# Kernel-feature attention scored a pair of heads at a time, from the two halves of the partitions

### Which function is being tuned?

```python
xn = x * d ** (-0.25)
u = jnp.einsum('bhnd,md->bhnm', xn, proj)
diag = 0.5 * jnp.sum(jnp.square(xn), axis=-1, keepdims=True)
if is_query:
    stab = jnp.max(u, axis=-1, keepdims=True)
else:
    stab = jnp.max(u, axis=(-2, -1), keepdims=True)
return ratio * (jnp.exp(u - diag - stab) + EPS)
...
k_sum = jnp.sum(k_p, axis=-2)
d_inv = 1.0 / jnp.einsum('bhnm,bhm->bhn', q_p, k_sum)
ctx = jnp.einsum('bhnm,bhnd->bhmd', k_p, qkv)
attn = jnp.einsum('bhnm,bhmd,bhn->bhnd', q_p, ctx, d_inv)
```

### What does the change do?

The heads are written out as Python loops. Scores are made a pair of heads at a time: each head's matmul contracts only the 64 partitions of its half, straight from the feature tensor, and the two heads write different PSUM banks. The five score groups of the next pair stand before every second turned group of the current pair. The two peaks of a pair are turned, reduced and spread together, before the last turned group of the pair. The copies to `htp` and `VF` are gone, and the exponentials of four heads are kept in place of two.

```diff
@@ tensor @@
+                def score(p, g):
+
+                    if p > 0:
+                        pe.wait_ge(s["q"], 2 * G5 * p + 2 * g)
+                    elif g >= 2:
+                        pe.wait_ge(s["q"], 2 * (g - 1))
+                    for t in (2 * g, 2 * g + 1):
+                        for i in range(2):
+                            half = slice(DH0 * i, DH0 * (i + 1))
+                            mm = pe.matmul(U(score_bank(p, g, i))[:, t % 2, :], k.FT[half, p, t * PT:(t + 1) * PT],
+                                           k.proj[half, i, :], start=True, stop=True)
+                    mm.then_inc(s["u"], 1)
+
+                def turn_peaks(p):
+                    pe.wait_ge(s["peak"], 2 * p + 2)
+                    for i in range(2):
+                        mm = pe.transpose(PEAKS[:, i, :], pk[:, i:i + 1], k.ident[0:PT, 0:PT])
+                    mm.then_inc(s["peakT"], 1)
...
+                for g in range(G5):
+                    score(0, g)
+                turn_peaks(0)
+                for p in range(PAIRS):
+                    pe.wait_ge(s["q"], 2 * G5 * (p + 1))
+                    for i in range(2):
+                        h = 2 * p + i
                         for g in range(G5):
-                            if not (last and j == 3):
-                                score(h + 1, (j + 1) % 4, g) if j < 3 else score_next(h + 1, g)
-                            turn_q(h, j, g)
...
+                            if p < PAIRS - 1 and (G5 * i + g) % 2 == 0:
+                                score(p + 1, (G5 * i + g) // 2)
+                            if p < PAIRS - 1 and i == 1 and g == G5 - 1:
+                                turn_peaks(p + 1)
+                            turn_q(h, g)
+                            if i == 0 and g == 0:
+                                spread_tops(p)
+                            if h >= 1 and g == 0:
                                 turn_context(h - 1)
...
+                            if h >= 1 and g == 1:
+                                pe.wait_ge(s["shift"], p + 1)
+                                attend(h - 1)
+                            if h >= 1 and g == 2:
                                 turn_output(h - 1)
...
+                        context(h)
@@ scalar @@
+                for p in range(PAIRS):
+                    for i in range(2):
+                        h = 2 * p + i
                         for g in range(G5):
...
+                            keep_turned(h, g)
+                            if h >= 1 and g == 0:
+                                keep_context(h - 1)
+                            if p < PAIRS - 1 and (G5 * i + g) % 2 == 0:
+                                exps(p + 1, (G5 * i + g) // 2)
                             if g == 1:
...
+                                decay(h)
+                            if h >= 1 and g == 1:
                                 keep_output(h - 1)
...
+                        store_context(h)
@@ vector @@
+                def biases(p, g):
+                    dve.wait_ge(s["u"], G5 * p + g + 1)
+                    for i in range(2):
+                        h = 2 * p + i
+                        rm = RM[:, place(h), 2 * g:2 * g + 2]
+                        dve.tensor_reduce(rm, U(score_bank(p, g, i)), AX.X, ALU.max).then_inc(s["max"], 1)
...
+                        if g == G5 - 1:
+                            dve.reduce_max(pk[:, i:i + 1], RM[:, place(h), :], AX.X).then_inc(s["peak"], 1)
...
+                for p in range(PAIRS):
+                    dve.wait_ge(s["q"], 2 * G5 * (p + 1))
+                    for i in range(2):
+                        h = 2 * p + i
                         for g in range(G5):
...
+                            if p < PAIRS - 1 and (G5 * i + g) % 2 == 0:
+                                biases(p + 1, (G5 * i + g) // 2)
+                            if i == 0 and g == 0:
+                                shift(p)
                             if g >= 2:
...
+                                keys(h, g - 2)
+                        if p < PAIRS - 1 and i == 1:
+                            top(p + 1)
+                        if h >= 1:
                             finish(h - 1)
```

More of the change, by code:

```diff
@@ L1106, in favor @@
 def favor(nc, k, a, background=None):
-    names = ("loaded", "copied", "u", "max", "bias", "peak", "peakT", "top", "spread", "shift", "decay", "q", "kp",
-             "turned", "qt", "vf", "ctx", "ct", "ctT", "cx", "ot", "otT", "num", "rden", "tmp", "added", "proj", "projT", "sq", "eps")
+    names = ("u", "max", "bias", "peak", "peakT", "top", "spread", "shift", "decay", "q", "kp", "turned", "qt", "ctx", "ct",
+             "ctT", "cx", "ot", "otT", "num", "rden", "tmp", "added", "eps")
     s = {n: k.sem(f"fav_{n}") for n in names}
-    SC = SC0
+    SC, G5, PAIRS = SC0, NT // 2, HEADS0 // 2
     with ExitStack() as ctx:
         sb = lambda n, sh: ctx.enter_context(nc.sbuf_tensor(n, sh, F32))
[L1114 to L1119, removed]
+        QE, KP, QT = sb("fav_QE", [PT, 4, NT, M0]), sb("fav_KP", [PT, NT, M0]), sb("fav_QT", [128, 2, 2, N])
+        CT1, OT, CX, eps = sb("fav_CT", [DH0 + 1, M0]), sb("fav_OT", [DH0 + 1, N]), sb("fav_CX", [128, 2, DH0 + 1]), sb("fav_eps", [128, 1])
+        RM, NB, SK = sb("fav_RM", [PT, 4, NT]), sb("fav_NB", [PT, 4, NT]), sb("fav_SK", [PT, NT])
+        pk, g1, NK = sb("fav_pk", [PT, 2]), sb("fav_g1", [1, 2]), sb("fav_NK", [PT, 2])
         RD, TM = sb("fav_RD", [PT, NT]), sb("fav_TM", [PT, NT, DH0])
-        U = k.PS[0:PT, 0:2, :].rearrange("p b (c m) -> p b c m", c=2)
+        U = lambda bank: k.PS[0:PT, bank, :].rearrange("p (c m) -> p c m", c=2)
         NUM = k.PS[0:PT, 4:6, 0:5 * (DH0 + 1)].rearrange("p b (c m) -> p b c m", c=5)
@@ L1125, in favor @@
         OUT = lambda b, n: k.PS[0:DH0 + 1, 4 + b, 0:n] if b < 2 else k.PS[0:DH0 + 1, 7, 256:256 + n]
+        PEAKS = k.PS[0:1, 7, 0:256].rearrange("p (a n) -> p a n", a=2)[:, :, 0:PT]
+        TOP = k.PS[0:PT, 7, 254:256]
+        place = lambda h: h % 4
+        score_bank = lambda p, g, i: (2 * (g % 2) if p == 0 else 0) + i
         with nc.Block() as block:
-            QUADS = HEADS0 // 4
-            G5 = NT // 2
             if background is not None:
@@ L1143, in _ @@
             def _(pe):
-                def turn_q(h, j, g):
-                    pe.wait_ge(s["q"], G5 * h + (g + 3))
-                    pe.wait_ge(s["qt"], G5 * h + (g + 1))
+                def score(p, g):
[9 more added lines that the diff above has]
+                    mm.then_inc(s["u"], 1)
@@ new lines, in turn_peaks, with spread_tops, turn_q @@
+                def turn_peaks(p):
[3 more added lines that the diff above has]
+                    mm.then_inc(s["peakT"], 1)
+                def spread_tops(p):
+                    pe.wait_ge(s["top"], p + 1)
+                    pe.matmul(TOP, k.ones[0:1, 0:PT], g1[:], start=True, stop=True).then_inc(s["spread"], 1)
+                def turn_q(h, g):
+                    n = G5 * h + g
+                    if n >= 2:
+                        pe.wait_ge(s["qt"], n - 1)
@@ L1147, in turn_q @@
                     for m in range(2):
                         for i in range(2):
-                            mm = pe.transpose(k.PS[:, 2 + (5 * j + g) % 2, (2 * m + i) * PT:(2 * m + i + 1) * PT],
-                                              QE[:, j % 2, 2 * g + i, m * 128:(m + 1) * 128], k.ident[0:PT, 0:PT])
+                            mm = pe.transpose(k.PS[:, 2 + n % 2, (2 * m + i) * PT:(2 * m + i + 1) * PT],
+                                              QE[:, place(h), 2 * g + i, m * 128:(m + 1) * 128], k.ident[0:PT, 0:PT])
@@ L1151, in turn_q, with context, turn_context @@
                     mm.then_inc(s["turned"], 1)
-                def turn_context(p):
-                    pe.wait_ge(s["ct"], p + 1)
+                def context(h):
+                    for t in range(NT):
+                        if t in (0, 4, 7):
+                            pe.wait_ge(s["kp"], G5 * h + {0: 3, 4: 4, 7: 5}[t])
+                        mm = pe.matmul(CTX, k.HV[:, t, h, :], KP[:, t, :], start=(t == 0), stop=(t == NT - 1))
+                    mm.then_inc(s["ctx"], 1)
+                def turn_context(h):
+                    pe.wait_ge(s["ct"], h + 1)
@@ L1156, in turn_context, with attend @@
                     for m in range(2):
-                        mm = pe.transpose(CTXT[:, m, :], CT1[:, m * 128:(m + 1) * 128],
-                                          k.ident[0:DH0 + 1, 0:DH0 + 1])
+                        mm = pe.transpose(CTXT[:, m, :], CT1[:, m * 128:(m + 1) * 128], k.ident[0:DH0 + 1, 0:DH0 + 1])
                     mm.then_inc(s["ctT"], 1)
[L1161 to L1165, removed]
+                def attend(h):
+                    pe.wait_ge(s["cx"], h + 1)
+                    pe.wait_ge(s["qt"], G5 * (h + 1))
+                    if h >= 1:
+                        pe.wait_ge(s["tmp"], h)
@@ L1166, in attend, with turn_output @@
```

(171 more changed lines are left out.)

### What did one profiled run look like?

How to read it: one execution, slowest core, us unless ns; L and a number is a source line. 1 busy time by engine, 2 the same in 40 slices (tenths; PEclk the granted TensorE clock), 3 DMA queues, 4 the chain that set the end, 5 groups by cost and what they waited for, 6 DMA issues and landing times. The chain is left out here.

```text
span 1974.5 us, 19157 instructions
## 1 busy us (share of the span) xinstructions
PE 1678.2 (85%) x6394; PEld 1016.9 (52%) x6395; DVE 971.7 (49%) x1933; ACT 643.2 (33%) x1195; POOL 381.5 (19%) x321
## 2 busy tenths in 40 slices
PE   4969999698999993999971999997978874878598
PEld 2646666455655552666641665554642222655364
DVE  6735554899971223112116211133868886656232
ACT  2545554653321110211111340011417763432121
POOL 0677773000000001344420001200000000000354
PEclk9989999799999995999995999998988895789799
DMA  5210000200303326444428200003000000035654
GB/s 149 48 33 2 2 2 4 64 1 4 75 22 115 115 76 215 126 123 125 131 80 217 81 0 0 1 0 112 0 0 1 0 1 11 3 125 156 177 175 127
DMA packets 89382, 133.41 MB, mean 68 GB/s; under 512 B 49072, under 2 KB 61336, under 8 KB 89052
## 3 DMA queue, kind: packets, MB, share of 16 engines
q1 hardware_dynamic: 54390, 84.73, 14.9%
q0 software_dynamic: 34912, 47.66, 9.3%
HBM read 101.80 MB, written 34.03 MB: 69 GB/s over the span
## 5 line engine op out<-in xcount | busy, mean ns | idle before, releaser
L477 POOL DMA_INDIRECT edge_list<-KEY,EPOS x160 | 196.7, 1229 | 114.8 <-issue 57.2
L1818 POOL DMA_INDIRECT moe_ring<-normal_rows,LT x40 | 48.5, 1213 | 661.5 <-DVE LT L1761 614.4
L1880 PE MATMUL PS<-moe_W,moe_ring 128*125 x480 | 166.5, 498 | 3.0 <-ACT moe_ring L1942 3.0
L1902 PE MATMUL PS<-moe_W,moe_ring 128*125 x480 | 161.7, 487 | 2.1 <-ACT moe_ring L1952 2.1
L2582 PE MATMUL PS<-lin_W,FT_layer 128*125 128x384 f32 x480 | 157.0, 491 | 5.0 <-PEq L2463 2.5
L544 PE MATMUL PS<-dst_hot,src_hot 125*125 125x500 bf16 (+1 forms) x630 | 125.8, 359 | 20.2 <-DVE dst_hot L672 20.2
L1011 PE MATMUL PS<-XN_layer,gcn_block 125*125 125x384 f32 x400 | 134.8, 494 | 0.0
L2582 PEld LDWEIGHTS PS<-lin_W,FT_layer 128*125 128x125 f32 x480 | 90.7, 189 | 71.3 <-issue 4.9
L1880 PEld LDWEIGHTS PS<-moe_W,moe_ring 128*125 128x125 f32 x480 | 89.1, 193 | 60.6 <-issue 8.6
L2309 PE MATMUL PS<-FT_layer,hx 125*65 125x500 f32 (+1 forms) x240 | 102.4, 573 | 19.8 <-DVE FT_layer L2258 11.2
L2000 DVE TENSOR_TENSOR moe_ring<-PS,moe_ring 125x768 f32<-125x768 f32 x40 | 38.3, 958 | 160.8 <-PE PS L1902 160.8
(11 more groups left out here) (355 smaller groups left out, 2815.3 us busy)
## 6 DMA issues: line engine op xcount, KB each, us to landing
moe_W<-in_L_ffn_w_fc SPq DMA_DIRECT2D x8, 1152.0 KB, 7.5
moe_W<-in_L_ffn_w_proj SPq DMA_DIRECT2D x8, 1152.0 KB, 13.9
moe_W<-in_L_ffn_W SPq DMA_DIRECT2D x8, 1152.0 KB, 10.4
lin_W<-in_L_mix_w_qkv SPq DMA_DIRECT2D x3, 2304.0 KB, 19.6
normal_rows<-moe_rt_Z SPq DMA_DIRECT2D x20, 336.0 KB
moe_sum_YG<-y_rows SPq DMA_DIRECT2D x10, 672.0 KB
X<-in_x SPq DMA_DIRECT2D x5, 672.0 KB
gcn_features<-open_HS SPq DMA_DIRECT2D x5, 672.0 KB
```

What stands on the lines that cost most here:

```text
L477: pool.indirect_dma_start(out=k.edge_list, out_offset=bass.IndirectOffsetOnAxis(ap=k.EPOS[:, c:c + 1], axis=0), in_=k.KEY[:, c:c + 1], in_ ...
L1880: mm = pe.matmul(k.PS[0:PT, 2 + j % 2, 0:F0], XT[:, c, :], W1[:, bass.ds(e, 1), c, :].rearrange("p o n -> p (o n)"), start=(c == 0), stop= ...
L1902: mm = pe.matmul(k.PS[0:PT, 5 + h, 0:HALF], GT[:, c, :], W2[:, bass.ds(e, 1), c, h * HALF:(h + 1) * HALF].rearrange("p o n -> p (o n)"), s ...
```

### How fast was the old version?

| | us |
|---|---|
| median of three runs | 1970.54 |
| lowest, highest | 1965.4, 1972.57 |
| the profiled execution, its own time | 1976.34 |
| its span in the trace | 1974.5 |

### What was predicted before the run?

TensorE, busy 48.77 of 50 us, was taken to set the attention's pace. Losses of 26 to 27 us against gains of 25 left about 2 us slower, changeovers perhaps adding a few: 1974 us, range 1960 to 1992.

### Faster or slower?

Change in run time: +0.3%.

The changed kernel takes 1976.88 us (median of 20 runs, 1967.8 to 1982.54), against 1970.51 us of the kernel before (20 runs, 1965.4 to 1977.67). The ratio is 1.003, with a 95% interval of 1.0019 to 1.0041: slower by about 6 us. The profiled execution took 1978.46 us, its span is 1976.7 us.

The account below looks back on a forecast made before the run.

Parts of the forecast that it names:

- near tie: Whole kernel: losses of 26 to 27 us against gains of 25, about 2 us slower; within 0.5% had chance 0.52.
- The gain on the scores: Attention loop on TensorE: 47.9 us of one-head groups become 25 two-head groups, gaining 24 us side by side, else 4.
- changeovers: Small changeover times in the attention could add a few us to the loss.
- The new waits: TensorE waits in the pairs: 4.2 us a pair, 21 over five pairs, about 2 more in the last pair.
- the forecast's strongest rival: Halves overlap fully, work moving up absorbs half the waits: 1959 us; faster by over 0.5% had chance 0.20.
- The opening: Start of the attention: two heads are scored before anything can be turned, costing about 3.5 us.
- spreads: Peaks of a pair: one spread fewer per pair may save about 1 us.
- the copies to `htp` and `VF` buy nothing: Dropped copies in the attention: no gain, since ScalarE and VectorE have room.

### Why was the prediction right, and what it had not seen?

The forecast was 1974 us, with a range of 1960 to 1992 us, and no change beyond 0.5% as the likeliest; measured were 1976.88 us, 0.3% more than before. The direction, the range and the rough balance of gain and loss hold. But the near tie came out by luck: the measured balance holds a term that the forecast did not have, the clock, and losses smaller than it forecast.

**The main cause of the slower time: TensorE's clock.** In the kernel before the granted clock is at its upper level all through the attention. In the changed kernel it falls to the lower level, half, in the opening and in four of five pairs of the traced execution. A fall costs 2.3 us a pair (37.1 us against 34.8 us of the pair that had none), and the opening's costs 5 us: 14 us together. With TensorE kept at work by useless matmuls in the same waits the clock stayed up, the stage went from 235.2 to 221.2 us, and the kernel took 1968.4 us against 1976.9 us. (The kernel gained less than the stage because a later stage with unchanged code ran 7.8 us longer in that trace, at a lower clock; why is open.) With only the opening filled it took 1970.6 us. The falls inside the pairs set in behind the wait of 0.98 us for the copies of the output, in the half-partition scores that follow it or right after them. The same order with scores over all partitions had the same waits and no fall, and the half-partition scores in an order without that wait had none either: the falls came where both met. What makes the chip drop the clock there stays open.

**The gain on the scores** was put at 24 us if the two halves run side by side (0.95 us a group of two heads). They do, but a group takes 1.06 us, so 55 x 0.87 - 25 x 1.06 = 21.4 us. Contracted over all partitions, one head after the other, a group takes 1.77 us and the kernel 1986.3 us: without the halves the new order loses 16.5 us to the kernel before. The Trainium skill (TensorEngine Tiling (Array Packing), section Overview) says that contractions of 64 or fewer rows can be up to twice as fast when the array is split; this trace agrees, with 1.77 / 1.06 = 1.7. Not all of it is won: the operation before such a group takes 0.10 us longer to the group's start (the output transposes 1.24 us, against 1.14 us before scores over all partitions), and the turned group behind it about 0.05 us longer. An estimate from these numbers, four such starts and five such ends a pair (the third group's start lies in a wait), is 3.2 us over five pairs, the few us that the forecast allowed for changeovers.

**The new waits** were named rightly and put a little too long, 4.2 us a pair. In a pair at the upper clock they are 1.35 us for the peaks (forecast 1.8), 0.72 for the third score group (0.8), 0.98 for the output copies (1.1) and 0.34 for the shift (0.5): 3.4 us, 17 over five pairs. An order that puts the scores made during a pair's second head before its first and third turned group, in place of its second and fourth, removes the wait for the copies and that for the peaks, and with them the falls, and brought 1958.5 us. That is the time of the forecast's strongest rival (1959 us, half of the waits gone by work that moves up), but it took another order to get there.

**The opening** was to cost 3.5 us more, because two heads must be scored before anything can be turned. With the clock up it costs 0.6 us: the first turned group then begins 13.5 us into the stage, against 12.9 us before the change. In the changed kernel as it stands it begins after 15.0 us, and the rest of the first head runs at half the clock.

**The sum** without the clock is thus a small gain. On one side stand 21.4 us of scores and 1.8 us of spreads (six fewer at 0.30 us), and a gain that the forecast left out: in the kernel before TensorE stood idle for 0.29 us before the output product of ten heads, 2.9 us.

```profile
208.82 4.38 PE L1168 MATMUL PS<-fav_QT,fav_CX 128*65 128x500 f32 x12 [0.29 <-issue]
```

On the other side stand 17 us of waits in the pairs, 3.2 of changeovers, 0.6 in the opening and 1 in the last pair, where one more wait of 0.98 us for the output copies stands than before. That makes the stage about 4.3 us shorter; with the waits filled it was 3.9 us shorter than in the kernel before, which agrees, though a sum of so many rounded terms can close by chance. The forecast's near tie was right by two errors that cancel: losses that were put too high (26 to 27 us of waits, against 18.6), and a clock that was taken to stay where it was and cost 14 us. That the copies to `htp` and `VF` buy nothing, since ScalarE and VectorE have room, fits this sum, which closes without them; it was not tried alone.

### What carries over to other kernels?

When an engine that was full gets short waits at new places, price the wait and the clock that may follow it: here a wait of 0.98 us, one of 3.4 us of waits a pair, was followed in most pairs by a stretch of half clock that cost another 2.3 us. Compare the granted clock of the two traces stretch by stretch before looking for a cause in the order of the work, and compare the changed stage by itself: here the stages behind it, with the same code, differed by 9 us between two traces. And when work is made ahead for several consumers, place it where the engine would otherwise wait, and leave a step between the last piece and whoever needs all of it.

### What did the runs show of the hardware?

- Two matmuls of 32-bit floats, over partitions 0 to 63 and 64 to 127 into different PSUM banks, run side by side: eight records of 256 columns in 1.06 us against 1.77 us over all partitions. Going into such a group and out of it costs time: the output transposes before it take 1.24 us to its start, against 1.14 us before scores over all partitions, and the first operation behind it is a little longer (four turned tiles 0.65 against 0.59 us). The Trainium skill (TensorEngine Tiling (Array Packing), section Tiling Modes) says that a change of the tiling drains the engine; these traces fit that, with about 0.15 us for both sides where no wait stands before the group, though no run parts the drain from other causes.
- Inside the pairs the granted clock fell to 0.50 in such a group, or right after it, where a wait of 0.98 us stood before the work ahead of it (ten output transposes), in four, four and three of five pairs of three executions, at different pairs. With the same wait and scores over all partitions it stayed at 1.00, and so it did with the same wait and no score behind it.
- Matmuls of the identity in the waits kept it at 1.00, and their own time cost nothing there: a pair took 34.8 us with them, as a pair without a fall did without them.
